# Routed experts: the down projection as three products of 192 columns into one sum

### What is the reference?

```python
for g in range(G):
    h = jax.nn.gelu(jnp.einsum('nd,edm->enm', xf, W1[g]) + b1[g][:, None, :], approximate=False)
    o = jnp.einsum('enm,emd->end', h, W2[g]) + b2[g][:, None, :]
    y = y + jnp.einsum('end,ne->nd', o, combine[:, g, :])
```

### Which lines change?

Each product of `h_hi` with the 384 columns becomes two products of 192 columns, and all three products are summed in the same 192 columns of a bank. VectorE's scaling and adding of the second half is gone, with its semaphore; ScalarE's scaling alone releases GpSimd and the bank.

```diff
-                            nc.tensor.matmul(ps[:, 0:2 * D], hh, wc_hl[:, w, m, :, :].rearrange("p a d -> p (a d)"),
-                                             start=(m == 0), stop=False)
+                            nc.tensor.matmul(ps[:, 0:D], hh, wc_hl[:, w, m, 0, :], start=(m == 0), stop=False)
+                            nc.tensor.matmul(ps[:, 0:D], hh, wc_hl[:, w, m, 1, :], start=False, stop=False)
                             mm = nc.tensor.matmul(ps[:, 0:D], hl, wc_hl[:, w, m, 0, :], start=False,
                                                   stop=(m == MC - 1))
...
                         a = nc.scalar.activation(y[:, w, i, :], k.bank[DOWN_BANK + 2 * w + i][:, 0:D], ACT.Identity,
                                                  scale=share[:, bass.ds(t * 2 + i, 1)])
-                    a.then_inc(S["half"], 1)
+                    a.then_inc(S["y"], 1)
...
-                if last:
-                    t, w, n = last
-                    dve.wait_ge(S["half"], t + 1)
-                    for i in range(2):
-                        a = nc.vector.scalar_tensor_tensor(y[:, w, i, :], k.bank[DOWN_BANK + 2 * w + i][:, D:2 * D],
-                                                           share[:, bass.ds(t * 2 + i, 1)], y[:, w, i, :],
-                                                           ALU.mult, ALU.add)
-                    a.then_inc(S["y"], 1)
```

More of the change, by code:

```diff
@@ L1136, in routed @@
     S = {n: k.sem("ro_" + n) for n in ("base", "landed", "share", "turned", "x_hi", "x", "up", "act", "h_hi", "h_lo", "down",
-                                       "y", "half", "chain", "var", "rstd",
+                                       "y", "chain", "var", "rstd",
                                        "normed", "t_turned", "x0", "x1", "wa_hi", "wa_lo", "wb_hi", "wb_lo", "wc_hi", "wc_lo")}
@@ L1390, in step @@
             def step(q, v):
-                one, two, last = unit(q, v, 1), unit(q, v, 2), unit(q, v, -1)
+                one, two = unit(q, v, 1), unit(q, v, 2)
                 if two:
```

### What did one profiled run look like?

One profiled execution on the slowest core, in us unless ns is written; L12 is line 12 of the kernel. 1 busy time (PEld: TensorE's weight loads), 2 busy tenths in 40 slices (PEclk: granted clock), 3 DMA queues, 4 the chain that ended last, 5 costly groups with the idle time before them and its releaser, 6 DMA issues. The chain is left out here.

```text
span 3274.4 us, 57507 instructions
## 1 busy us (share of the span) xinstructions
PE 2557.2 (78%) x16440; PEld 2169.5 (66%) x16440; DVE 1948.6 (60%) x4491; ACT 1338.3 (41%) x3125; POOL 1014.8 (31%) x682
## 2 busy tenths in 40 slices
PE   4676697256888998998899839465899996679996
PEld 2454444135888898888899825454566665579996
DVE  3545213695988988998899949744353545321113
ACT  2333001003777777777778714311223232023333
POOL 2443000002777877787778710000000000000001
PEclk8666567556999999999999969687677677589998
DMA  6554400015988988998899820780000000010000
GB/s 178 142 150 126 140 0 1 16 35 146 216 215 208 216 219 213 216 217 209 211 222 236 206 49 1 131 151 10 4 1 0 0 0 3 0 54 17 8 1 32
DMA packets 265417, 344.01 MB, mean 105 GB/s; under 512 B 94937, under 2 KB 197860, under 8 KB 265158
## 3 DMA queue, kind: packets, MB, share of 16 engines
q1 hardware_dynamic: 207974, 254.60, 29.3%
q0 software_dynamic: 57344, 88.12, 14.1%
HBM read 280.83 MB, written 60.99 MB: 104 GB/s over the span
## 5 line engine op out<-in xcount | busy, mean ns | idle before, releaser
L1199 POOL DMA_INDIRECT sum_scratch<-ro_y,ro_target x256 | 493.1, 1926 | 182.2 <-DMA sum_scratch<-ro_y,ro_target 96.5
L1305 PE MATMUL bank<-ro_wc_hl,ro_h_hi 128*128 128x384 f32 x1536 | 478.8, 378 | 0.2 <-DVE ro_wc_hl L1432 0.2
L1210 POOL DMA_INDIRECT ro_xq<-table_scratch,ro_source x256 | 362.3, 1415 | 218.1 <-DMA ro_source<-slots_scratch 132.5
L1307 PE MATMUL bank<-ro_wc_hl,ro_h_lo 128*128 128x192 f32 x1536 | 394.4, 257 | 0.0
L1333 ACT ACTIVATE ro_hT<-bank,ro_b 128x256 f32<-128x256 f32 x768 | 350.5, 482 | 14.4 <-PE bank L1284 4.1
L1307 PEld LDWEIGHTS bank<-ro_wc_hl,ro_h_lo 128*128 128x128 f32 x1536 | 305.8, 199 | 0.0
L1305 PEld LDWEIGHTS bank<-ro_wc_hl,ro_h_hi 128*128 128x128 f32 x1536 | 301.6, 196 | 0.4 <-DVE ro_wc_hl L1432 0.4
L1420 DVE TENSOR_TENSOR ro_h_lo<-ro_hT,ro_h_hi 128x512 fp32r<-128x512 f32 x384 | 266.5, 694 | 13.2
L1280 PE MATMUL bank<-ro_ga_hi,ro_wa_hi 128*128 128x256 f32 x768 | 225.5, 294 | 42.0 <-ACT ro_hT L1333 36.1
L2343 DVE SCALAR_TENSOR_TENSOR xn<-bank,combine,xn 128x192 f32 (+1 forms) x96 | 40.1, 418 | 301.7 <-PE bank L2281 301.7
L1281 PE MATMUL bank<-ro_ga_lo,ro_wa_hi 128*128 128x256 f32 x768 | 215.9, 281 | 0.0
(11 more groups left out here) (415 smaller groups left out, 6045.3 us busy)
## 6 DMA issues: line engine op xcount, KB each, us to landing
ro_wc<-in_w SPq DMA_DIRECT2D x128, 576.0 KB
ro_wa<-in_w SPq DMA_DIRECT2D x128, 384.0 KB
ro_wb<-in_w SPq DMA_DIRECT2D x256, 192.0 KB
image_scratch<-tk_hT SPq DMA_DIRECT2D x64, 192.0 KB, 3.4
filters_scratch<-hz SPq DMA_DIRECT2D x2, 3456.0 KB, 20.7
hy_T<-filters_scratch SPq DMA_DIRECT2D x24, 288.0 KB
hy_T<-filters_scratch SPq DMA_DIRECT2D x24, 252.0 KB
hy_T<-filters_scratch SPq DMA_DIRECT2D x24, 216.0 KB
```

The costliest lines, as they stand in the source:

```text
L1199: nc.gpsimd.indirect_dma_start(out=d["sum"], out_offset=bass.IndirectOffsetOnAxis(ap=target[:, w, i:i + 1], axis=0), in_=y[:, w, i, :], in ...
L1210: nc.gpsimd.indirect_dma_start(out=xq[:, w, i, :], out_offset=None, in_=d["table"], in_offset=bass.IndirectOffsetOnAxis(ap=source[:, w, i: ...
L1305: nc.tensor.matmul(ps[:, 0:2 * D], hh, wc_hl[:, w, m, :, :].rearrange("p a d -> p (a d)"), start=(m == 0), stop=False)
L1307: mm = nc.tensor.matmul(ps[:, 0:D], hl, wc_hl[:, w, m, 0, :], start=False, stop=(m == MC - 1))
```

### How long did it take before?

| what | value |
|---|---|
| time, median of three | 3252.77 us |
| time of the profiled execution, and its span | 3276.23 us, 3274.4 us |
| granted TensorE clock, share of full, over the span | 0.81 |
| the same from 1200 to 1400 us, in the routed loop | 0.97 |
| busy from 1200 to 1400 us: PE, DVE, ACT, POOL | 180.49, 177.40, 148.15, 150.52 us |
| DMA engines' busy share and rate in that stretch | 0.90, 215 GB/s |

### Did it help?

The kernel now needs 1.0% less time.

The changed kernel takes 3225.36 us (median of four, 3211.26 to 3232.04) against 3253.98 us for the kernel before beside it: ratio 0.9898, 95% interval 0.9853 to 0.9943. Measured once more, in ten executions, it took 3226.45 us and the ratio was 0.9967, interval 0.9928 to 1.0006. So it is faster by something between nothing and 1.5%: the first interval leaves out a ratio of 1, the second just takes it in. Ten executions of the kernel before on one chip ran from 3213.82 to 3252.03 us, which is why a single profile proves little here.

What follows compares the result with a forecast made beforehand. The prediction took GpSimd's ring of scatter, gather and landing for the bound, VectorE close behind. From 3252.8 us it took 19 for VectorE's relief and added 6 for TensorE's products: 3240 us, between 3200 and 3290.

Steps and rivals of the forecast that it cites:

- 19 us less for VectorE's removed work: Routed loop: dropping VectorE's two additions shortens it 0.15 us a unit on average, about 19 us for 128 units.
- 6 us more for TensorE's added work: Routed loop: twelve more matmuls and weight loads a unit, +0.1 us a unit, mostly hidden by waiting, cost about 6 us.
- GpSimd's ring: Routed loop: scatter, gather and landing taken for the bound; scatter waited 67.9 us, TensorE 44.8 us, in 80 units.
- three products of 192 columns at 0.10 us each: TensorE in the routed loop: three products at 0.08 to 0.12 us; near 0.10 it is +0.1 us a unit.
- the case that the prediction feared: TensorE, routed loop: weight loads hold each product to 0.12 us, 0.07 us times 1536 triples, 108 us.
- the loss that was feared, 3288 us: Whole kernel: about 3288 us if a third of TensorE's 108 us is not hidden; slower by over 0.2% given 0.3.

### Why was the prediction right in its time and partly wrong in its reasons?

The predicted time, 3240 us within 3200 to 3290, held: 3225 us was measured, and 3226 us once more. The two terms of the sum did not: 19 us less for VectorE's removed work and 6 us more for TensorE's added work were both wrong. That their sum came so near is in part luck, and in part what the prediction had right, that neither engine sets the loop's pace.

- **What held: GpSimd's ring bounds the loop, not VectorE.** In the routed loop GpSimd issues two scatters and two gathers for each unit, and a unit's scatter waits until the one before has landed; that ring was taken for the bound. GpSimd's 700 us from 1000 to 1700 us are filled by these instructions, their issue and the landing of DMAs, before the change and after, and it never waited for an answer. With VectorE's three long subtractions (the low parts of the weights) cut to an eighth and a sixth, which leaves out work that the answer needs, a scatter went from 1.90 to 1.64 us, a gather from 1.48 to 1.13 us, and the kernel to 3138 us, ratio 0.9699. That cut also takes some 2.3 us of VectorE's work from a unit (7.8 to 5.4 us) and frees the weights' buffers sooner. Less work for VectorE is not by itself a gain: with only its two additions removed, 0.7 us a unit, the kernel took 3258 us against 3237 us, ratio 1.0046 (1.0007 to 1.0085). When the weights arrive was not tried by itself.
- **The step that failed: VectorE's removed additions were to bring 19 us.** They bring nothing. GpSimd, as the prediction itself said, was not waiting for the answer but for its own earlier scatter (61.7 us in 700 after the change). By themselves they made the kernel slightly slower (1.0046), and the three products with VectorE's work left in place were as fast as the change: 3208 us, ratio 0.988 (0.9808 to 0.9951), with the additions between ScalarE and the scatter, and 3222 us, 0.9981 (0.9937 to 1.0026), with work of the same size beside that path. VectorE's freed time became waiting for ScalarE, 87.9 us in 700 in place of 20.2 us.
- **The term that was mis-sized: three products of 192 columns at 0.10 us each in place of a pair of 384 and 192 columns, +0.1 us a unit.** They take 0.112 us each, 0.335 in place of 0.285 us for a pair, so +0.60 us a unit, 77 us in the loop. That is near the case that the prediction feared, 0.12 us a product and 108 us. The Trainium skill, TensorE: Matmul & The Clock Gate, section LDWEIGHTS, gives columns over 1.2 as the nanoseconds of a weight load, 107 ns for 128 columns as an estimate; the 0.112 us steps of this trace agree with it.
- **What hid that cost:** TensorE was not the one that the loop waited for. Its waits for gathered rows and for ScalarE fell from 69.5 us for 80 units (44.8 and 24.7), 0.87 us a unit, to 27.8 us for 82 (26.8 and 1.0), 0.34 us a unit, which is nearly all of the 0.60 us. The granted clock in the loop went from 0.97 to 0.99. That is why the loss that was feared, 3288 us, did not come. With the subtractions cut less of it is hidden, and the same three products cost 31 us (3169 against 3138 us; 1014 against 986 us for the loop).
- **The main cause of the measured outcome**, a time within about 1% of before, is that ring: it takes in TensorE's added 0.60 us a unit and passes on nothing of VectorE's relief. What gain there is comes with the three products and not with the relief: 0.988 and 0.9981 with the three products and VectorE's work kept, 1.0046 with the relief alone. That a longer TensorE unit by itself shortens the loop is what the kernel before with six more products of 128 columns a unit, which add zero, points to: 1056 and 1065 us for the loop in two profiles, against 1096 and 1075 us. Two profiles of one kernel differ by up to 21 us, so this is likely and not shown; the time of that kernel did not fall.
- **How the two halves act on the ring** is read from timelines, and no run moved it alone. VectorE's three subtractions stand in a row of 3.2 us, and a gather or scatter that begins beside them is held until they are over. With longer TensorE work (three products, or the pair and the six products that add zero) and VectorE's two operations kept, 19 to 27 of 256 gathers were held, GpSimd's gathers and scatters took 829 to 837 us in all, and the loop 1056 to 1065 us (four profiles). In the kernel before it was 48 and 44 gathers, 855 and 848 us, and loops of 1096 and 1075 us. With the relief alone it was 74 gathers, 910 us and 1103 us. The change has both halves and comes out near where it began: 34 and 41 gathers, 850 and 858 us, loops of 1073 and 1085 us. So the relief seems to move the gathers under the subtractions, and to give back most of what the longer TensorE unit brings.
- **What stays open** is the size. The ratio was 0.9898 and, measured again, 0.9967 with an interval that reaches 1.0006; the changed kernel's loop was 24 us shorter than that of the kernel before in one pair of profiles and 10 us longer in another. The granted clock in the loop rose too, and no run moved it alone. The six products that add zero went with a shorter loop and not with a shorter kernel (0.9995 and 1.0026), as the attention stage, whose code is the same, took 490 and 481 us in place of 468 and 466. Some 8 us of that are TensorE idle there without a wait that the profile shows; the first of the two profiles was also granted less clock there, 0.70 in place of 0.73. Why was not found.

### What carries over to other kernels?

Where an engine waits in a ring that another one sets, its own work can grow and cost nothing, and taking work off a third engine can bring nothing: ask which wait ends last, and whether the work taken off was between that wait and its end. Before valuing an operation by its busy time, look at what runs beside the ring's own instructions; here cutting three subtractions was worth 3%, though TensorE's matmuls had waited for them for only 0.2 us in the whole execution. Look at the spread too, and not only at the mean: a mean gather of 1.4 us was made of gathers of about 1 us and of 2.5 to 3.3 us. And take a second profile of each kernel before a loop's length is explained, as two of the same kernel differed by 21 us.

### What did the runs show of the hardware that was not expected?

GpSimd's indirect DMA instructions are held by a row of VectorE instructions beside them. In the kernel before, 48 of 256 gathers began from 0.25 us before VectorE's three long subtractions to 0.62 us after their beginning, and each ended 3.04 to 3.07 us after that beginning, so that it took 2.45 to 3.32 us; 33 gathers that had begun 0.30 to 0.46 us before them ran on beside the first and took 0.95 to 0.99 us. With the subtractions cut short none took over 1.6 us, so it is these that hold them. They have both operands in SBUF. The Trainium skill, SBUF — State Buffer, section Who interferes with whom, says that a VectorE instruction with two SBUF inputs contends with a GpSimd instruction that reads SBUF, and infers that it does not hold up the making of descriptors. The trace agrees with the first: the instructions that issue indirect DMAs, which read their row numbers from SBUF, are held; which part of their work waits it does not show. The splitting of `h_lo`, also with two operands in SBUF, did little harm: 143 scatters beside it, and beside none of the three, took 1.66 us in the mean, 15 beside neither 1.58 us. Its instructions take 0.69 us and have others between them, so there is less to wait for; that this is the reason was not tried.

A matmul of 192 columns was followed by the next product 0.08 us after its start where pairs of 384 and 192 columns alternate, and 0.112 us after it where all have 192 (a pair takes 0.285 us, three take 0.335 us): the pair is the cheaper, with the same columns in all.

The granted TensorE clock of the whole span moves with the time of an execution without any change of code: in the ten later executions of the changed kernel it was 0.817 at the longest, 3242.01 us, and 0.825 at the shortest, 3201.3 us. The attention stage alone took from 451 us at a granted clock of 0.77 to 490 us at 0.70.
